# A selective scan on five engines: TensorE adds the even state's product before it makes the inputs of two pairs ahead, instead of after

## The chip, the core and the metric

The kernel runs on one core of a Trainium2 chip. The engines of that core work side by side and meet at semaphores: TensorE (PE in the profile; PEld is its weight loading), VectorE (DVE), ScalarE (ACT), GpSimd (POOL) and SyncE (SP, which here issues DMAs). The metric is the device time of one execution in microseconds (us): 4017.57 us, the median of three runs (4008.91 to 4026.52).

## The reference, cut to what matters

Two sequences of 2048 tokens and 2048 channels pass through a feed-forward block, a selective state-space scan and the feed-forward block again. The change lies in the scan:

```python
A  = -exp(A_log)                          # 2048 channels x 16 states
dt = softplus(dt_in @ dt_proj_w.T + dt_proj_b)
dA  = exp(dt[..., None] * A)              # decay of each channel, state and token
dBx = dt[..., None] * B[:, :, None, :] * x[..., None]   # input of each state
def step(h, inp):                         # token after token
    dA_t, dBx_t, C_t = inp
    h = dA_t * h + dBx_t
    y = einsum('bdn,bn->bd', h, C_t)      # sum over the 16 states
    return h, y
y = scan(step) + D * x
```

## The kernel before, in words

The program has four parts, one behind the other: feed-forward, projection, scan, feed-forward. The scan cuts the tokens into 8 chunks of 512 and the channels into 16 blocks of 128. One chunk and one block are a *step*: 128 steps, counted by `i` (a loop over pairs of chunks) and `j` (0 to 31 within a pair). A tile has 128 channels on the partitions and 512 tokens along the row. Below, a prime marks the next step: scan 4' is scan 4 of the step that follows.

In a step each of the 16 states `n` goes through these hands:

- ScalarE makes the decay of state `n` (L1362), up to eight states ahead.
- TensorE makes the inputs of two states at a time, a *pair* `p` (`make_inputs`, the matmuls in L1581): 16 small matmuls into `bx[p % 2]`, a PSUM tile of which there are two. The wait in front of them is for the scan of the second state that used this tile, four states earlier.
- VectorE runs the recurrence along the tokens for state `n` (`scan`, L1499); it waits for the decay, for the inputs, and for slots.
- GpSimd multiplies the scanned state by C (L1538): the product of state `n`, in one of four `ch` slots. A slot comes free when TensorE has added what was in it.
- TensorE adds the product to the step's sum in PSUM (`add`, the matmuls in L1607): four transposing matmuls. The wait in front of them is for the product.

Between these stand, once a step: on TensorE `start_sum` (L1592), `add_x` (L1600, behind add 3), `turn_u` (L1564, behind add 7) and `make_z` (L1558, in the pass n = 14, the projection for two steps on); on VectorE `make_dt` (L1480) in front of scan 5 and `make_u` (L1487) in front of scan 6, both for the next step; on ScalarE the three passes of the softplus (L1332, L1336, L1340), the first of which waits for `make_z` and the last of which `make_dt` waits for.

Each engine runs its own list in the order in which the program writes it, so the order of TensorE's list is the loop in `step` of the tensor block. In pass `n` (even) it makes the inputs of pair `n // 2 + 2`: for n = 0 pair 2 (states 4 and 5), and for n = 12 and 14 pairs 0 and 1 of the next step. These inputs wait for scan n + 1. "Inputs(14)" below means those made in pass 14.

Of the kernel before, what the change touches and what calls it, by code (L numbers as in the profile page):

```python
# [1197 lines left out]
def scan_program(nc, tag, s, x_in, normed, projected, x_out, f):  # L1198
# [7 lines left out]
    with ExitStack() as ctx:  # L1206
# [34 lines left out]
        def at(i, j):  # L1241

            return i * PAIR + j

        def used(i, j, n):

            return at(i, j) * S + n + 1
# [8 lines left out]
        def every(e, step):  # L1256

            with e.Fori(0, CHUNKS // 2 - 1, 1) as i:
                for j in range(PAIR):
                    step(i, j, PAIR)  # L1260
            for j in range(PAIR):
                step(CHUNKS // 2 - 1, j, PAIR - 1 - j)

        def chunk_of(i, j):

            return i * 2 + j // DT, j // DT % 2
# [276 lines left out]
        @block.tensor  # L1543
        def _(pe):
            pe.sem_inc(s["summed"], GSLOTS)
            pe.sem_inc(s["skip"], ONE)
            pe.sem_inc(s["x_used"], TWO)
            pe.sem_inc(s["u_turned"], ONE)
            pe.sem_inc(s["bx"], 2 * COUPLES)
            pe.wait_ge(s["const"], 80)  # L1550
            pe.wait_ge(s["zeroed"], 2)

            def make_z(i, j):

                c, par = chunk_of(i, j)
                pe.wait_ge(s["dt_in"], c * 16 + 16)
                pe.wait_ge(s["neg_dt"], at(i, j) + 1)
                PE.matmul(z[:, :], wdt[:, j % DT, :], dt_in[:, par, :], start=True, stop=True).then_inc(s["z"], 1)  # L1558

            def turn_u(i, j):  # L1560
                pe.wait_ge(s["u"], TWO + at(i, j) + 1)
                pe.wait_ge(s["u_time"], ONE + at(i, j))
                for a in range(NB):
                    mm = PE.transpose(turned_u[:, a * P:(a + 1) * P], u_sb[:, a * P:(a + 1) * P], ident[:, :])  # L1564
                mm.then_inc(s["u_turned"], 1)

            def make_inputs(i, j, p):

                c, par = chunk_of(i, j)
                if j % DT == 0:
                    pe.wait_ge(s["b_diag"], c * DIAGS + (p + 1) * 2 * NB)
                if p == 0:
                    pe.wait_ge(s["u_time"], ONE + at(i, j) + 1)
                pe.wait_ge(s["scan"], used(i, j, 2 * p + 1) + RSLOTS - XSLOTS)
                for a in range(NB):
                    for lane in range(2):
                        rows, first = slice(lane * LANES, (lane + 1) * LANES), lane * T + a * P  # L1580
                        mm = PE.matmul(bx[p % 2][:, first:first + P], u_time[rows, j % 2, a, :],  # L1581
                                       b_diag[rows, par, p, a, :, :].rearrange("p t e -> p (t e)"),
                                       start=True, stop=True)
                mm.then_inc(s["bx"], 1)

            def start_sum(i, j):

                h = j % 2
                pe.wait_ge(s["o_in"], at(i, j) + 1)
                pe.wait_ge(s["xn_d"], TWO + at(i, j) + 1)  # L1590
                for a in range(NB):
                    mm = PE.matmul(acc[h][:, a * P:(a + 1) * P], xn_d[:, a * P:(a + 1) * P], ident[:, :],  # L1592
                                   start=(a == 0), stop=False, is_transpose=True)
                mm.then_inc(s["skip"], 1)

            def add_x(i, j):

                h = j % 2
                pe.wait_ge(s["x_blk"][h], i * (PAIR // 2) * 16 + (j // 2) * 16 + 16)
                PE.matmul(acc[h][:, :], ident[:, :], x_blk[:, h, :, :].rearrange("p a c -> p (a c)"),  # L1600
                          start=False, stop=False).then_inc(s["x_used"], 1)

            def add(i, j, n):

                pe.wait_ge(s["scaled"], HSLOTS + used(i, j, n))
                for a in range(NB):
                    mm = PE.matmul(acc[j % 2][:, a * P:(a + 1) * P], ch[:, n % GSLOTS, a * P:(a + 1) * P], ident[:, :],  # L1607
                                   start=False, stop=(n == S - 1 and a == NB - 1), is_transpose=True)
                mm.then_inc(s["summed"], 1)

            def step(i, j, left):
                start_sum(i, j)
                for n in range(S):
                    p = n // 2 + 2
                    if n % 2 == 0 and (p < COUPLES or left >= 1):
                        make_inputs(i, j + p // COUPLES, p % COUPLES)
                    add(i, j, n)
                    if n == 3:
                        add_x(i, j)
                    if n == 7 and left >= 1:  # L1620
                        turn_u(i, j + 1)
                    if n == 14 and left >= 2:
                        make_z(i, j + 2)

            make_z(0, 0)
            turn_u(0, 0)
            for p in range(2):
                make_inputs(0, 0, p)
            make_z(0, 1)
            every(pe, step)  # L1630


# [80 lines left out]
```

## Time and profile before

| | |
|---|---|
| median of three runs | 4017.57 us (4008.91 to 4026.52) |
| the profiled execution | 4018.54 us, span 4016.7 us |
| TensorE matmul busy, weight loads busy | 3519.9 us (88%), 2551.8 us (64%) |
| VectorE busy | 3357.6 us (84%) |
| ScalarE, GpSimd busy | 2686.8 us, 2671.0 us |
| mean granted TensorE clock | 0.933 |

Busy times are sums of instruction spans. Instructions of one engine overlap by a little in the rows (a scan lasts 1.25 us and the next may start 1.17 us after it), so pace is read from the starts. A gap of under 150 ns between two instructions is not listed as idle. Matmul ends are modelled; starts of weight loads are not, so TensorE's order is followed by its weight loads.

### The profile page before, as it was taken

To read this page: it belongs to the slowest core of one execution; us is meant where nothing else is said; L and a number is where in the kernel's file an instruction comes from. 1 tells how busy PE (TensorE), PEld (TensorE's weight loads), DVE (VectorE), ACT (ScalarE), POOL (GpSimd) and SP (SyncE) were. 2 spreads that over 40 slices of the span, in tenths; PEclk is the share of its full clock that TensorE was granted. 3 is DMA by queue.
4 is the path that set the end of the run, shared out by engine and by line. 5 is a ranking of instruction groups with operands and counts; after the bars stand their busy time and mean duration, and the time that the engine had idled before them with its cause. 6 is when DMAs were issued, how large, how long until landed. Compare 5 with 4: busy or idle time off the path is not lost. (4 is left out here: it accounts for less than half of the span.)

```text
span 4016.7 us, 101818 instructions
## 1 busy us (share of the span) xinstructions
PE 3519.9 (88%) x33256; PEld 2551.8 (64%) x33256; DVE 3357.6 (84%) x5317; ACT 2686.8 (67%) x5414; POOL 2671.0 (66%) x2449
## 2 busy tenths in 40 slices
PE   8358757989999999999999999999999999852778
PEld 6222224567777777777777777877777777740222
DVE  7969126089999999999999999999999999787850
ACT  5744347767767777777776777777677777555434
POOL 0011110069999999999998999999999999301111
PEclk9669879989999999999999999999999999875989
DMA  9137379643122113213212312211321111650735
GB/s 323 70 95 189 92 206 368 217 97 71 41 45 62 52 35 80 51 39 66 62 41 46 73 41 53 62 52 35 73 59 40 39 40 36 202 197 16 211 97 138
DMA packets 362402, 382.84 MB, mean 95 GB/s; under 512 B 80781, under 2 KB 212493, under 8 KB 361613
## 3 DMA queue, kind: packets, MB, share of 16 engines
q1 hardware_dynamic: 238494, 237.80, 20.6%
q10 hardware_dynamic: 123440, 138.96, 12.3%
q8 instruction: 275, 4.51, 0.5%
q14 instruction: 193, 1.58, 0.1%
HBM read 240.91 MB, written 135.79 MB: 94 GB/s over the span
## 5 line engine op out<-in xcount | busy, mean ns | idle before, releaser
L1538 POOL TENSOR_TENSOR scan_ch<-scan_hs,scan_c_bc 128x512 f32<-128x512 f32 x2048 | 2531.1, 1282 | 202.5 <-DMA scan_c_bc<-projected 116.2
L1499 DVE TENSOR_TENSOR_SCAN scan_hs<-scan_decay,scan_h_last,scan_bx 128x512 f32<-128x512 f32 x2048 | 2439.3, 1258 | 36.4 <-PE scan_bx L1581 32.9
L1362 ACT ACTIVATE scan_decay<-scan_neg_dt,scan_a_pos 128x512 f32<-128x512 f32 x2048 | 1405.5, 711 | 0.2 <-DVE scan_hs L1499 0.2
L1581 PE MATMUL scan_bx<-scan_b_diag,scan_u_time 64*128 64x128 f32 x16384 | 1200.3, 286 | 25.7 <-DVE scan_hs L1499 20.2
L1607 PE MATMUL scan_acc<-scan_ident,scan_ch 128*128 128x128 f32 x8192 | 1193.6, 282 | 18.0 <-POOL scan_ch L1538 9.3
L1581 PEld LDWEIGHTS scan_bx<-scan_b_diag,scan_u_time 64*128 64x128 f32 x16384 | 1004.4, 189 | 291.0 <-DVE scan_hs L1499 155.1
L1607 PEld LDWEIGHTS scan_acc<-scan_ident,scan_ch 128*128 128x128 f32 x8192 | 886.2, 141 | 261.0 <-POOL scan_ch L1538 93.1
L459 POOL TENSOR_TENSOR ffn_mixed_rows<-ffn_mixed_rows,ffn_const 128x16 f32<-128x16 f32 x4 | 11.6, 2896 | 451.1 <-DVE ffn_mixed_rows L308 451.1
L1332 ACT ACTIVATE scan_ln1p<-scan_work 128x512 f32<-128x512 f32 x128 | 76.8, 600 | 314.0 <-PE scan_work L1558 314.0
L469 POOL TENSOR_TENSOR ffn_pre_blk<-ffn_const,ffn_ms 128x128 f32<-128x128 f32 x64 | 26.5, 417 | 349.7 <-PE ffn_xp L577 263.7
L593 PE MATMUL ffn_yp<-ffn_wb,ffn_xpT 128*128 128x512 f32 x512 | 250.1, 634 | 0.0
L745 ACT ACTIVATE ffn_y_sb<-ffn_yp 128x512 f32<-128x512 f32 x64 | 38.2, 597 | 217.8 <-issue 161.1
L1349 ACT ACTIVATE scan_u_time<-scan_turned_u 128x512 f32<-128x512 f32 x128 | 76.5, 597 | 159.5 <-PE scan_turned_u L1564 159.5
L763 ACT ACTIVATE ffn_mixed_rows<-ffn_op,ffn_ms_off 128x512 f32<-128x512 f32 x256 | 155.0, 689 | 36.0 <-PE ffn_op L615 35.9
L557 PE MATMUL ffn_turned<-ffn_hoff,ffn_const 128*128 128x256 f32 x8 | 4.8, 707 | 193.8 <-DVEq L943 193.8
L593 PEld LDWEIGHTS ffn_yp<-ffn_wb,ffn_xpT 128*128 128x128 f32 x512 | 100.5, 207 | 107.0 <-issue 104.0
L476 POOL TENSOR_TENSOR ffn_mix_blk<-ffn_const,ffn_ms 128x32 f32<-128x32 f32 x256 | 58.4, 260 | 153.1 <-PE ffn_op L615 153.1
L1387 ACT ACTIVATE scan_b_diag<-scan_lane_mask,scan_b_time 128x64 f32<-128x64 f32 x448 | 152.6, 341 | 0.0
L1558 PE MATMUL scan_work<-scan_dt_in,scan_wdt 65*128 65x512 f32 x256 | 132.5, 599 | 4.9 <-DVE scan_dt_in L1472 4.9
L1116 PE MATMUL project_tp<-project_const,project_xh 128*128 128x128 f32 x512 | 72.4, 303 | 68.5 <-ACT project_xh L194 44.0
L1600 PE MATMUL scan_acc<-scan_x_blk,scan_ident 128*128 128x512 f32 x256 | 131.9, 597 | 0.0
L1375 ACT ACTIVATE scan_h_last<-scan_hs,scan_keep_now 128x4 f32<-128x4 f32 x256 | 75.3, 294 | 83.8 <-DVE scan_hs L1499 79.4
(187 smaller groups left out, 3594.1 us busy)
## 6 DMA issues: line engine op xcount, KB each, us to landing
ffn_xh<-x_dram SPq DMA_DIRECT2D x32, 1024.0 KB, 6.1
x<-ffn_mixed_rows ACTq DMA_DIRECT2D x128, 256.0 KB, 3.9
project_xh<-x SPq DMA_DIRECT2D x32, 1024.0 KB, 8.0
normed<-project_xT ACTq DMA_DIRECT2D x8, 4096.0 KB, 20.0
scan_xn<-normed SPq DMA_DIRECT2D x128, 256.0 KB, 2.8
scan_x_blk<-x SPq DMA_DIRECT2D x128, 256.0 KB, 2.7
x<-scan_o_sb ACTq DMA_DIRECT2D x128, 256.0 KB, 2.2
ffn_xh<-x SPq DMA_DIRECT2D x32, 1024.0 KB, 6.4
```

The source lines that it names most:

```text
L593: mm = PE.matmul(yp[:, :], xpT[:, k * GT:(k + 1) * GT], wb[:, k, :], start=(k == 0), stop=(k == KB - 1))
L763: A.activation(mixed_rows[:, h * Q + r, :], op[r][:, :], ACT.Identity, bias=ms_off[:, r, bass.ds(n, 1)]).then_inc(s["o_out"], 1)
L1332: A.activation(ln1p[:, :], z[:, :], ACT.Abs).then_inc(s["soft"], 1)
L1349: A.activation(u_time[:, j % 2, :, :].rearrange("p a c -> p (a c)"), turned_u[:, :], ACT.Copy).then_inc(s["u_time"], 1)
L1362: A.activation(decay[:, n % RSLOTS, :], neg_dt[:, j % 2, :], ACT.Exp, scale=a_pos[:, j % DT, n:n + 1]).then_inc(s["decay"], 1)
L1387: A.activation(b_diag[:, par, p, a, :, e], lane_mask[:, :], ACT.Copy, scale=b_time[:, par, a, 2 * p + e:2 * p + e + 1]).then_inc(s["b_diag ...
L1499: V.tensor_tensor_scan(hs[:, n % HSLOTS, :], decay[:, n % RSLOTS, :], bx[n // 2 % 2][:, n % 2::2], h_last[:, j % DT, n:n + 1], ALU.mult, A ...
L1538: POOL.tensor_tensor(ch[:, n % GSLOTS, :], hs[:, n % HSLOTS, :], c_bc[:, par, n, :], ALU.mult).then_inc(s["scaled"], 1)
L1558: PE.matmul(z[:, :], wdt[:, j % DT, :], dt_in[:, par, :], start=True, stop=True).then_inc(s["z"], 1)
L1581: mm = PE.matmul(bx[p % 2][:, first:first + P], u_time[rows, j % 2, a, :], b_diag[rows, par, p, a, :, :].rearrange("p t e -> p (t e)"), st ...
L1600: PE.matmul(acc[h][:, :], ident[:, :], x_blk[:, h, :, :].rearrange("p a c -> p (a c)"), start=False, stop=False).then_inc(s["x_used"], 1)
L1607: mm = PE.matmul(acc[j % 2][:, a * P:(a + 1) * P], ch[:, n % GSLOTS, a * P:(a + 1) * P], ident[:, :], start=False, stop=(n == S - 1 and a ...
```

## The change

In the loop over the states of one step, the call that adds the product of state `n` moves ahead of the call that makes inputs. The work is the same; the lists of the other four engines do not change.

```diff
@@ -1612,9 +1612,9 @@
                 start_sum(i, j)
                 for n in range(S):
                     p = n // 2 + 2
+                    add(i, j, n)
                     if n % 2 == 0 and (p < COUPLES or left >= 1):
                         make_inputs(i, j + p // COUPLES, p % COUPLES)
-                    add(i, j, n)
                     if n == 3:
                         add_x(i, j)
                     if n == 7 and left >= 1:
```

The end of a step and the start of the next on TensorE, before: inputs(14), add 14, make_z (`scan_work`), add 15, start_sum (`scan_xn_d`), inputs(0'), and then add 0' and add 1' in one run of eight.

```order
L1577 REGISTER_ALU
L1581 MATMUL scan_bx<-scan_b_diag,scan_u_time 128x128 x8
L1605 REGISTER_ALU
L1607 MATMUL scan_acc<-scan_ident,scan_ch 128x128 x4
L1556 ISA
L1558 MATMUL scan_work<-scan_dt_in,scan_wdt 128x512
L1605 REGISTER_ALU
L1607 MATMUL scan_acc<-scan_ident,scan_ch 128x128 x4
L1592 MATMUL scan_acc<-scan_ident,scan_xn_d 128x128 x4
L1577 REGISTER_ALU
L1581 MATMUL scan_bx<-scan_b_diag,scan_u_time 128x128 x8
L1605 REGISTER_ALU
```

The same place now, from add 14 to inputs(0'):

```order
L1607 MATMUL scan_acc<-scan_ident,scan_ch 128x128 x4
L1577 REGISTER_ALU
L1581 MATMUL scan_bx<-scan_b_diag,scan_u_time 128x128 x8
L1556 ISA
L1558 MATMUL scan_work<-scan_dt_in,scan_wdt 128x512
L1605 REGISTER_ALU
L1607 MATMUL scan_acc<-scan_ident,scan_ch 128x128 x4
L1592 MATMUL scan_acc<-scan_ident,scan_xn_d 128x128 x4
L1605 REGISTER_ALU
L1607 MATMUL scan_acc<-scan_ident,scan_ch 128x128 x4
L1577 REGISTER_ALU
L1581 MATMUL scan_bx<-scan_b_diag,scan_u_time 128x128 x8
```

Add 14 has moved from behind inputs(14) to in front of it, and add 0' from behind inputs(0') to in front of it; make_z, add 15 and start_sum keep their order between the two.

In the middle of a step on TensorE, before: the inputs of a pair, then the two adds of the pair that is being summed as one run of eight, twice over.

```order
L1577 REGISTER_ALU
L1581 MATMUL scan_bx<-scan_b_diag,scan_u_time 128x128 x8
L1605 REGISTER_ALU
L1607 MATMUL scan_acc<-scan_ident,scan_ch 128x128 x8
L1577 REGISTER_ALU
L1581 MATMUL scan_bx<-scan_b_diag,scan_u_time 128x128 x8
L1605 REGISTER_ALU
L1607 MATMUL scan_acc<-scan_ident,scan_ch 128x128 x8
```

The same place now:

```order
L1607 MATMUL scan_acc<-scan_ident,scan_ch 128x128 x4
L1577 REGISTER_ALU
L1581 MATMUL scan_bx<-scan_b_diag,scan_u_time 128x128 x8
L1607 MATMUL scan_acc<-scan_ident,scan_ch 128x128 x4
L1605 REGISTER_ALU
L1607 MATMUL scan_acc<-scan_ident,scan_ch 128x128 x4
```

The inputs of a pair now stand between the adds of the even and the odd state; the odd add and the next even add follow each other.

## Rows read from the trace of the kernel before

**Rows 1.** Windows: 290 us in the middle of the scan; busy times by engine.
```profile
core 0: us, PE busy (x) PEld busy (x) DVE busy (x) ACT busy (x) POOL busy (x), PEclk, DMA share, GB/s
1510.00:1800.00 290.00, 289.12 (x2953) 231.97 (x2952) 289.56 (x262) 222.95 (x457) 285.31 (x232) 1.00 0.22 56
```
**Rows 2.** Timeline, VectorE: start, length; scan 6, and scan 6 a step later.
```profile
1881.05 1.27 DVE L1499 TENSOR_TENSOR_SCAN scan_hs<-scan_decay,scan_h_last,scan_bx 128x512 f32<-128x512 f32 x1
...
1901.12 1.27 DVE L1499 TENSOR_TENSOR_SCAN scan_hs<-scan_decay,scan_h_last,scan_bx 128x512 f32<-128x512 f32 x1
```
**Rows 3.** Timeline, VectorE: scans 15, 0', 2', 3', 4', then make_dt.
```profile
1891.61 1.25 DVE L1499 TENSOR_TENSOR_SCAN scan_hs<-scan_decay,scan_h_last,scan_bx 128x512 f32<-128x512 f32 x1
1892.78 1.25 DVE L1499 TENSOR_TENSOR_SCAN scan_hs<-scan_decay,scan_h_last,scan_bx 128x512 f32<-128x512 f32 x1
...
1895.12 1.25 DVE L1499 TENSOR_TENSOR_SCAN scan_hs<-scan_decay,scan_h_last,scan_bx 128x512 f32<-128x512 f32 x1
1896.30 1.25 DVE L1499 TENSOR_TENSOR_SCAN scan_hs<-scan_decay,scan_h_last,scan_bx 128x512 f32<-128x512 f32 x1
1897.58 1.28 DVE L1499 TENSOR_TENSOR_SCAN scan_hs<-scan_decay,scan_h_last,scan_bx 128x512 f32<-128x512 f32 x1
...
1898.77 0.68 DVE L1480 SCALAR_TENSOR_TENSOR scan_work<-scan_work,scan_ln1p 128x512 f32<-128x512 f32 x1
```
**Rows 4.** Timeline, TensorE weight loads: add 13, inputs(14) to inputs(0'), adds 0' and 1'.
```profile
1892.36 0.42 PEld L1607 LDWEIGHTS scan_acc<-scan_ident,scan_ch 128*128 128x128 f32 x4 [0.28 <-POOL scan_ch L1538]
1892.95 0.97 PEld L1581 LDWEIGHTS scan_bx<-scan_b_diag,scan_u_time 64*128 64x128 f32 x16 [0.17 <-DVE scan_hs L1499]
1894.04 0.42 PEld L1607 LDWEIGHTS scan_acc<-scan_ident,scan_ch 128*128 128x128 f32 x4
1894.43 0.30 PEld L1558 LDWEIGHTS scan_work<-scan_dt_in,scan_wdt 65*128 65x128 f32 x2
1894.97 0.14 PEld L1607 LDWEIGHTS scan_acc<-scan_ident,scan_ch 128*128 128x128 f32 x1 [0.24 <-POOL scan_ch L1538]
1895.40 0.36 PEld L1607 LDWEIGHTS scan_acc<-scan_ident,scan_ch 128*128 128x128 f32 x3 [0.29 <-issue]
1895.73 0.47 PEld L1592 LDWEIGHTS scan_acc<-scan_ident,scan_xn_d 128*128 128x128 f32 x4
1896.37 0.97 PEld L1581 LDWEIGHTS scan_bx<-scan_b_diag,scan_u_time 64*128 64x128 f32 x16 [0.17 <-issue]
1897.46 0.86 PEld L1607 LDWEIGHTS scan_acc<-scan_ident,scan_ch 128*128 128x128 f32 x8
```
**Rows 5.** Timeline, GpSimd: sixteen products (6 to 5'), and products 13, 14, 0'.
```profile
1882.40 19.77 POOL L1538 TENSOR_TENSOR scan_ch<-scan_hs,scan_c_bc 128x512 f32<-128x512 f32 x16 [0.31 <-DVE scan_hs L1499]
...
1891.04 1.28 POOL L1538 TENSOR_TENSOR scan_ch<-scan_hs,scan_c_bc 128x512 f32<-128x512 f32 x1
1892.28 1.27 POOL L1538 TENSOR_TENSOR scan_ch<-scan_hs,scan_c_bc 128x512 f32<-128x512 f32 x1
...
1894.74 1.26 POOL L1538 TENSOR_TENSOR scan_ch<-scan_hs,scan_c_bc 128x512 f32<-128x512 f32 x1
```
**Rows 6.** Timeline, ScalarE: first and last pass of the softplus.
```profile
1895.60 0.60 ACT L1332 ACTIVATE scan_ln1p<-scan_work 128x512 f32<-128x512 f32 x1 [2.40 <-PE scan_work L1558]
...
1898.08 0.62 ACT L1340 ACTIVATE scan_ln1p<-scan_ln1p 128x512 f32<-128x512 f32 x1
```
**Rows 7.** Waits, 800 to 3400 us: engine, line, awaited; sum us, times, longest.
```profile
DVE scan_hs L1499 <- PE scan_bx L1581: 32.7, 46, 6.0
DVE scan_u_sb L1487 <- DMA scan_xn<-normed: 20.9, 5, 4.6
...
POOL scan_ch L1538 <- PE scan_acc L1607: 5.9, 2, 3.7
```
**Rows 8.** Windows and timeline (weight loads) where a chunk starts: the clock at 0.50.
```profile
1840.50:1847.30 6.80, 6.38 (x42) 5.83 (x44) 5.05 (x5) 3.31 (x7) 6.69 (x6) 0.50 0.67 133
...
1840.92 1.78 PEld L1581 LDWEIGHTS scan_bx<-scan_b_diag,scan_u_time 64*128 64x128 f32 x16 [4.97 <-DVE scan_hs L1499]
1842.93 1.56 PEld L1607 LDWEIGHTS scan_acc<-scan_ident,scan_ch 128*128 128x128 f32 x8 [0.23 <-issue]
```

## The prediction

> **What bounds the kernel now.** I read the busy times of a stretch in the middle of the scan first. There VectorE is busy for 289.56 of 290 us and TensorE's matmuls for 289.12, but its weight loads only for 231.97 and GpSimd for 285.31 [rows 1]. Two engines look full, so the second look has to decide which of them sets the pace, and the third has to say how long each may be late.
>
> Second, VectorE's own starts. From one scan 6 to the next a step lasts 1901.12 - 1881.05 = 20.07 us [rows 2]. Scans follow each other 1.17 us apart (1891.61, 1892.78), but from scan 3' to scan 4' it is 1.28 (1896.30, 1897.58) [rows 3]: 0.11 us late, too short for a listed wait, yet VectorE does wait there.
>
> Third, TensorE's weight loads over the step boundary. Inputs(14) begin at 1892.95, when scan 15 has ended, and from there TensorE's list runs through without a free place: add 14 at 1894.04, make_z at 1894.43, add 15 from 1894.97, start_sum at 1895.73, inputs(0') at 1896.37 and the next add at 1897.46 [rows 4]. Scan 1' ended near 1895.2 (0.08 after scan 2' started, as scan 15 did after scan 0' [rows 3]), so inputs(0') did not start when their scan allowed it but when the list reached them. 1.21 us after their start scan 4' begins, at 1897.58. So once a step TensorE's list, from inputs(14) to inputs(0'), is on the path, with nothing in reserve: what is put into it there is paid by VectorE.
>
> GpSimd is not paced by TensorE. Once scan 6 has released it, it works sixteen products off without a pause, 19.77 us for 16, 1.24 each [rows 5]; it starts behind each scan and falls back by 0.07 a state, until make_dt and make_u let it catch up.
>
> **The change part by part.** Nothing is added or removed; TensorE issues the same matmuls and no DMA moves. What moves is the even add with its wait for a product. I follow it through the boundary just read.
>
> 1. The wait in front of add 14. It now heads the line, so inputs(14) no longer start at scan 15's end but behind product 14. That product ends at 1892.28 + 1.27 = 1893.55 [rows 5]. Add 13 began 0.04 after its product (1891.04 + 1.28 = 1892.32, add at 1892.36), so add 14 begins at 1893.59. From an add's first load to the inputs behind it, it is 0.59 us (1892.36 to 1892.95) [rows 4]. Inputs(14) then start at 1894.18 instead of 1892.95: +1.23.
>
> 2. Make_z. It followed inputs(14) by 1.48 us, with add 14 between; now it follows them directly, by the 1.09 that inputs take (1892.95 to 1894.04) [rows 4]. 1894.18 + 1.09 = 1895.27 instead of 1894.43: +0.84. Add 15 and start_sum stand behind make_z as before, and their products are ready (product 15 ends before 1894.8); they move by the same 0.84.
>
> 3. Add 0' stands in front of inputs(0'). Product 0' ends at 1896.00 [rows 5], and start_sum would be at 1896.57, so this add does not wait; it takes its own time, half of the 0.86 of eight loads, 0.43 [rows 4]. Inputs(0') start at 1896.37 + 0.84 + 0.43 = 1897.64: +1.27.
>
> 4. Scan 4' starts 1.21 behind them, at 1898.85 instead of 1897.58: +1.27.
>
> Is any of it given back later in the step? Make_dt, scan 5, make_u and scan 6 follow scan 4' on VectorE one by one, so scan 6' is 1.27 late, product 6' with it, and product 14' comes eight unbroken products later. The loop closes through GpSimd: 20.07 + 1.27 = 21.34 us a step. The 0.11 that VectorE waits already is part of the same path and hides nothing.
>
> Make_z's 0.84 reaches make_dt by way of the softplus: its last pass ends at 1898.08 + 0.62 = 1898.70 [rows 6], would end at 1899.54, and make_dt cannot start before 1898.77 + 1.27 = 1900.04 anyway [rows 3]. Covered by scan 4', with 0.5 to spare; without that cover it would cost nearly its 0.84, as make_dt now starts 0.07 behind that pass.
>
> The other seven couples of a step get the same coupling: scan n + 4 may not start before product n's end plus 0.04 + 0.59 + 1.21 = 1.84 us. For n = 12 the product ends at 1891.04 and some hundredths, which gives 1892.9 for scan 0' against 1892.78: 0.1 late. For n = 14, 1893.55 + 1.84 = 1895.39 against 1895.12 for scan 2': 0.27 late. Both come earlier in the same step, GpSimd has products in hand meanwhile, and the path to scan 4' runs beside them. They are no extra terms: VectorE merely takes part of the 1.27 in three places. Early in the step (n = 6 to 10) GpSimd is less far behind and nothing waits; for n = 2 and 4 make_dt and make_u lie between and give the inputs over a microsecond.
>
> Bounds of the price. No row shows an add that waits in front of inputs at this place. Least: if TensorE's list had room at the boundary after all, the 0.27 at scan 2' alone would remain. Most: each of the two moved adds costs one more change from an add to inputs (0.17 idle in rows 4), 1.27 + 0.34 = 1.61. I take 1.27, since every piece of it is a spacing of this very place. Below nothing it could only go if inputs were ready earlier, and step 1 has them later.
>
> How many steps pay. There are 128 steps, so 127 boundaries. At some VectorE waits for something else anyway: five times make_u waits for a transfer of xn, 20.9 us in all, and among the 46 listed waits of scans for inputs are some of up to 6.0 us [rows 7], where chunks begin. A delay of 1.27 in scan 4' disappears in a later arrival of the transfer. I leave out eight boundaries, the five and three more: 119 x 1.27 = 151 us. The profiled execution took 4018.54 us; 4018.54 + 151 = 4169.7, forecast **4170 us**. The runs' median, 4017.57, is 1 us below that execution and inside its own spread.
>
> **The rivals.**
>
> *TensorE's free time takes it up.* Weight loads fill 231.97 of 290 us, so a fifth of TensorE is free [rows 1], and a wait of under a microsecond in front of an add could vanish in it: 4018 us. Against it: that free time lies in the middle of the step, in gaps of 0.2 to 0.3 us before inputs and adds, and none of it between 1892.95 and 1897.46 [rows 4]. The Trainium skill, "Perfetto Trace Analysis", section "Identifying the Most-Contended Engine", says that the matmuls' busy time is no good measure of how full TensorE is and that the weight loads' share is a better one. By that rule TensorE has room here and the sum would be nil; the average in the row agrees with it, but the place that decides is full by both measures.
>
> *Only the coupling costs.* If the list at the boundary closes up by itself, 0.27 a step stays: 127 x 0.27 = 34 us, 4053 us. For it: loads of add 15 already slip in while make_z runs (0.14 at 1894.97). Against it: the other three loads waited until 1895.40.
>
> *The other side: faster.* The adds free the `ch` slots and finish sums earlier, TensorE spends its gaps before inputs on an add, inputs come no later than needed. Then the 0.11 at scan 4' goes in 127 steps, 14 us, with GpSimd's 5.9 us of waits for adds [rows 7]: 4018.5 - 20 = 3999 us. It decides if product n ends before scan n + 1. It does so nowhere in these rows: product 14 ends at 1893.55, scan 15 at 1891.61 + 1.25 = 1892.86.
>
> *The clock.* Where a chunk begins TensorE was idle for 4.97 us and then ran at 0.50, the lower of its two levels (1.2 GHz); inputs took 1842.93 - 1840.92 = 2.01 us there, not 1.09 [rows 8]. If the new gaps brought that on in one step out of four, the 5.3 us from product 14 to scan 4' (1893.55 to 1898.85), nearly all TensorE's, would double: 32 x 5.3 = 170 us more, about 4340 us. Against it: new gaps are under 1 us each, and gaps of 0.3 in a full stretch go with 1.00 [rows 1].
>
> **How the numbers follow.** The loop through product 14 and scan 4': 0.82. Taken up by free time: 0.05. Only the coupling: 0.06. Faster: 0.03. The clock: 0.04. About 0.5% (20 us) is what a measurement of this kernel can tell from no change, so: faster 0.03, the same 0.05, slower 0.92. The range: at the top 127 x 1.45 = 184 us, between the price taken and the most, 4203; at the bottom a little over half the price, 119 x 0.7 = 83, 4102. The least price, 4053, and the clock stay outside.
>
> **What would show it.** Right: step length near 21.3 us from scan 6 to scan 6'; scan 4' more than 2 us behind scan 3', with a listed wait for `scan_bx` in nearly every step, at some 120 us or more in all; inputs(14) 0.6 us behind add 14's first load, which starts at the end of product 14; VectorE's busy share of the scan near 94%; GpSimd listed as waiting for scans before more products than one a step. Wrong in step 1: add 14 starts well before product 14's end of the old trace, counted from scan 6. Wrong in step 3: inputs(0') less than 4 us behind add 14. Wrong in the closing of the loop: scan 4' late, but scan 6 to scan 6' still near 20.1 us.

## The result: 3.6% slower, and the profile after

The changed kernel takes 4162.87 us in the median of four runs (4145.55 to 4164.55), the kernel before 4020.03 us in its four runs by then; the ratio is 1.0359, 95% interval 1.0329 to 1.0388. That is 143 us more where 151 were forecast; 4163 lies inside the range. The profiled execution of the changed kernel took 4145.55 us with a span of 4143.8, 127.1 us more than the span before, and is the fastest of its four runs.

First the windows, 290 us in the middle of the scan of the changed kernel, with the columns of [rows 1]:

```profile
core 0: us, PE busy (x) PEld busy (x) DVE busy (x) ACT busy (x) POOL busy (x), PEclk, DMA share, GB/s
1560.00:1850.00 290.00, 277.51 (x2776) 219.12 (x2777) 275.51 (x246) 211.69 (x434) 269.15 (x218) 1.00 0.19 50
```

VectorE is down from 289.56 to 275.51 us of 290 (95%), and so is every other engine. None is full any more: a loop through several engines sets the pace.

Next VectorE's timeline in the changed kernel, the counterpart of [rows 2] and [rows 3]: scan 6, then scans 2', 3', 4', and scan 6'.

```profile
1929.88 1.27 DVE L1499 TENSOR_TENSOR_SCAN scan_hs<-scan_decay,scan_h_last,scan_bx 128x512 f32<-128x512 f32 x1
...
1944.21 1.28 DVE L1499 TENSOR_TENSOR_SCAN scan_hs<-scan_decay,scan_h_last,scan_bx 128x512 f32<-128x512 f32 x1
1945.41 1.25 DVE L1499 TENSOR_TENSOR_SCAN scan_hs<-scan_decay,scan_h_last,scan_bx 128x512 f32<-128x512 f32 x1
1947.67 1.28 DVE L1499 TENSOR_TENSOR_SCAN scan_hs<-scan_decay,scan_h_last,scan_bx 128x512 f32<-128x512 f32 x1 [1.01 <-PE scan_bx L1581]
...
1951.22 1.27 DVE L1499 TENSOR_TENSOR_SCAN scan_hs<-scan_decay,scan_h_last,scan_bx 128x512 f32<-128x512 f32 x1
```

Scan 6 to scan 6' is 1951.22 - 1929.88 = 21.34 us, the forecast figure. Scan 4' comes 2.26 us behind scan 3' (1.28 before) and is now listed as waiting 1.01 us for its inputs.

TensorE's weight loads of the changed kernel at the same boundary: add 14, inputs(14), make_z, add 15 in two parts, start_sum, add 0', inputs(0'). Compare [rows 4].

```profile
1942.41 0.42 PEld L1607 LDWEIGHTS scan_acc<-scan_ident,scan_ch 128*128 128x128 f32 x4 [0.37 <-POOL scan_ch L1538]
1943.00 0.97 PEld L1581 LDWEIGHTS scan_bx<-scan_b_diag,scan_u_time 64*128 64x128 f32 x16 [0.17 <-issue]
1944.09 0.30 PEld L1558 LDWEIGHTS scan_work<-scan_dt_in,scan_wdt 65*128 65x128 f32 x2
1944.63 0.14 PEld L1607 LDWEIGHTS scan_acc<-scan_ident,scan_ch 128*128 128x128 f32 x1 [0.24 <-issue]
1945.06 0.36 PEld L1607 LDWEIGHTS scan_acc<-scan_ident,scan_ch 128*128 128x128 f32 x3 [0.29 <-issue]
1945.39 0.47 PEld L1592 LDWEIGHTS scan_acc<-scan_ident,scan_xn_d 128*128 128x128 f32 x4
1945.83 0.47 PEld L1607 LDWEIGHTS scan_acc<-scan_ident,scan_ch 128*128 128x128 f32 x4
1946.46 0.97 PEld L1581 LDWEIGHTS scan_bx<-scan_b_diag,scan_u_time 64*128 64x128 f32 x16 [0.17 <-issue]
```

Add 14 now waits for product 14 (POOL, 0.37). Behind it no wait for another engine is listed; what idle time there is stands as "issue", for which the view shows no releaser. The starts follow each other by 0.59 to inputs(14), 1.09 to make_z, 2.37 to inputs(0'), 1.21 to scan 4'. Each is the spacing that the prediction took from [rows 3] and [rows 4].

GpSimd's timeline of the changed kernel, for [rows 5]: it is released by scan 6, works on through product 14 (the first of the pair in the second row), and pauses after fourteen products.

```profile
1931.23 17.30 POOL L1538 TENSOR_TENSOR scan_ch<-scan_hs,scan_c_bc 128x512 f32<-128x512 f32 x14 [0.49 <-DVE scan_hs L1499]
...
1941.09 2.50 POOL L1538 TENSOR_TENSOR scan_ch<-scan_hs,scan_c_bc 128x512 f32<-128x512 f32 x2
1949.03 1.28 POOL L1538 TENSOR_TENSOR scan_ch<-scan_hs,scan_c_bc 128x512 f32<-128x512 f32 x1 [0.51 <-DVE scan_hs L1499]
```

Product 6 starts at 1931.23 and product 14 at 1941.09, 1.23 us each, as before. The product that starts at 1949.03 is that of the late scan 4': GpSimd has run out of work and waits 0.51 us, which it did not do at this place before.

Last the waits of the changed kernel from 800 to 3550 us (sum, times, longest), for [rows 7]:

```profile
PEld scan_acc L1607 <- POOL scan_ch L1538: 278.5, 630, 9.0
POOL scan_ch L1538 <- DVE scan_hs L1499: 205.1, 386, 3.2
...
DVE scan_hs L1499 <- PE scan_bx L1581: 146.9, 132, 10.5
```

Scans wait for inputs 132 times (128 steps), 146.9 us in all against 32.7 in [rows 7]. GpSimd waits for scans about three times a step.

Two cheap views locate the cost from here on: the ratio, and the step length. One row gives the latter, the first and last start of thirteen make_u in the middle of the scan; their distance over 12 is a step. The kernel before, then the changed one (duration min/median/max in ns, first to last start):

```profile
L1487 DVE TENSOR_TENSOR scan_u_sb<-scan_work,scan_xn x13: 665/666/668, 1531.9 to 1772.9; 128x512 f32<-128x512 f32 x13
L1487 DVE TENSOR_TENSOR scan_u_sb<-scan_work,scan_xn x13: 662/665/668, 1564.1 to 1820.3; 128x512 f32<-128x512 f32 x13
```

That is 20.08 and 21.35 us: +1.27. The starts are given to 0.1 us, so a step length read in this way is good to about 0.01.

### The profile page after: what moved, and what is told of

It is laid out like the page before. It is cut to its first block and busy times, and to the rows that moved or that the text cites. A ratio compares the mean times of both kernels' runs of the same rounds, so it can differ in the third digit from the quotient of the medians.

```text
span 4143.8 us, 101818 instructions
## 1 busy us (share of the span) xinstructions
PE 3561.5 (86%) x33256; PEld 2549.6 (62%) x33256; DVE 3392.9 (82%) x5317; ACT 2692.1 (65%) x5414; POOL 2681.8 (65%) x2449
## 5 line engine op out<-in xcount | busy, mean ns | idle before, releaser
L1499 DVE TENSOR_TENSOR_SCAN scan_hs<-scan_decay,scan_h_last,scan_bx 128x512 f32<-128x512 f32 x2048 | 2474.7, 1264 | 155.9 <-PE scan_bx L1581 146.9
L1607 PE MATMUL scan_acc<-scan_ident,scan_ch 128*128 128x128 f32 x8192 | 1289.1, 283 | 132.7 <-POOL scan_ch L1538 92.9
L1607 PEld LDWEIGHTS scan_acc<-scan_ident,scan_ch 128*128 128x128 f32 x8192 | 895.4, 141 | 497.1 <-POOL scan_ch L1538 283.3
L1558 PE MATMUL scan_work<-scan_dt_in,scan_wdt 65*128 65x512 f32 x256 | 145.3, 649 | 4.9 <-DVE scan_dt_in L1472 4.9
```

The source lines that it names most:

```text
L1499: V.tensor_tensor_scan(hs[:, n % HSLOTS, :], decay[:, n % RSLOTS, :], bx[n // 2 % 2][:, n % 2::2], h_last[:, j % DT, n:n + 1], ALU.mult, A ...
```

## Experiments

The theory: once a step, TensorE's list from add 14 (or inputs(14)) to inputs(0') is on the path, and the change puts 1.23 - 0.39 + 0.43 us into it. The rivals: every moved add costs alike; or only an add that really waits costs anything. The kernel before was measured again beside these runs: its median is 4018.84 us beside the first four runs on record (the three single moves and the wait), 4019.61 beside the next four (make_z and xn), 4020.17 beside the last two (adds 2 to 10, and both moves together).

### Only add 0, only add 14, only the six adds between

Three kernels, shown in one cut against the kernel before; they differ in the line that sets `early` (the conditions of the other two stand behind it):

```diff
+                    early = n == 0        # n == 14;  2 <= n <= 12 and n % 2 == 0
+                    if early:
+                        add(i, j, n)
                     if n % 2 == 0 and (p < COUPLES or left >= 1):
                         make_inputs(i, j + p // COUPLES, p % COUPLES)
-                    add(i, j, n)
+                    if not early:
+                        add(i, j, n)
```

> Only add 0 moves in front of its inputs; the other seven pairs stay as before. Theory (TensorE's list at the step boundary is on the path): product 0' is ready, so only the add's own 0.43 us enters in front of inputs(0'); step 20.07 + 0.43 = 20.50 us, 119 to 127 steps, +51 to +55 us, ratio 1.013. Rival 'every pair pays alike' (each of the eight moved adds holds its inputs back by the same amount): one eighth of the measured +143 us, +18 us, ratio 1.004. Rival 'only waits cost' (an add that has nothing to wait for is free): 0, ratio 1.000.

Measured: 4067.62 us, ratio 1.0116 (1.0088 to 1.0144).

> Only add 14 moves. Theory: inputs(14) wait for product 14 (+1.23 us) but add 14 no longer stands between them and make_z (-0.39), so the list arrives 0.84 later at inputs(0'); step 20.91 us, +100 to +107 us, ratio 1.025 to 1.027. With the add-0 run this must sum to the whole change. Rival 'every pair pays alike': +18 us, 1.004. Rival 'only waits cost': this pair alone has the long wait on the path, so nearly all of +143 us, 1.036.

Measured: 4104.47 us, ratio 1.0216 (1.0187 to 1.0244).

> Adds 2, 4, 6, 8, 10 and 12 move, adds 0 and 14 stay. Theory: pairs up to 10 cost nothing worth a measurement; inputs(12) wait for product 12 (it ends near 1891.08 in the old trace: add at 1891.12, inputs 1891.71, add 13 at 1892.80 instead of 1892.36), which pushes inputs(14) back by 0.44; step 20.51 us, +52 to +56 us, ratio 1.013. Rival 'every pair pays alike': six eighths of +143, +107 us, 1.027. Rival 'only waits cost' at the boundary: 0, since neither boundary add waits more, ratio 1.000.

Measured: 4065.06 us, ratio 1.0111 (1.0077 to 1.0146). The thirteen make_u of the three kernels, in this order:

```profile
L1487 DVE TENSOR_TENSOR scan_u_sb<-scan_work,scan_xn x13: 661/666/668, 1561.4 to 1807.4; 128x512 f32<-128x512 f32 x13
L1487 DVE TENSOR_TENSOR scan_u_sb<-scan_work,scan_xn x13: 662/665/667, 1549.7 to 1800.7; 128x512 f32<-128x512 f32 x13
L1487 DVE TENSOR_TENSOR scan_u_sb<-scan_work,scan_xn x13: 661/665/668, 1551.9 to 1798.0; 128x512 f32<-128x512 f32 x13
```

Steps of 20.50, 20.92 and 20.51 us; expected were 20.50, 20.91 and 20.51. The totals fell short of what was expected, most of all for add 14: +49 us (51 to 55 expected), +86 (100 to 107) and +46 (52 to 56). The price of a step came as expected, so the shortfall lies outside this stretch; the part on the chunk starts shows where that of the changed kernel lies. Add 0 waits for nothing and still costs its 0.42, so 'only waits cost' falls; the eight adds do not pay alike. Adds 0 and 14 together give 0.42 + 0.84 = 1.26, the whole change. The 0.43 of the six between is not on top of it in the changed kernel: there add 14 waits for product 14 anyway, and what pushes the list back ahead of that wait disappears in it. With add 14 moved alone it waits 0.80 us for its product, in the changed kernel 0.37, so 0.43 went there. The row of the former:

```profile
1902.21 0.42 PEld L1607 LDWEIGHTS scan_acc<-scan_ident,scan_ch 128*128 128x128 f32 x4 [0.80 <-POOL scan_ch L1538]
```

### Adds 2 to 10 without add 12

```diff
+                    early = 2 <= n <= 10 and n % 2 == 0
```

> Adds 2, 4, 6, 8 and 10 move, adds 0, 12 and 14 stay: it tells whether add 12 alone made the cost of the run with adds 2 to 12. Theory: inputs(10) behind product 10 push inputs(12) back by 0.36, and what is left of it in front of inputs(14) is 0.09 us; step 20.17 us, +11 us, ratio 1.003. Rival 'all six of those pairs shared the 0.43': five sixths of it, step 20.43, +38 us, ratio 1.0095.

Measured: 4030.28 us, ratio 1.0029 (1.0012 to 1.0045).

```profile
L1487 DVE TENSOR_TENSOR scan_u_sb<-scan_work,scan_xn x13: 664/665/668, 1533.9 to 1775.9; 128x512 f32<-128x512 f32 x13
```

242.0 / 12 = 20.17, +0.09. Five of the eight moves cost almost nothing; by the difference to the third run (0.43), add 12 made nearly all of its cost. That the list has free places behind the five, in which their delay is taken up before the boundary, is the reading that fits.

### The wait without the move

```diff
+                    if n == 14:
+                        pe.wait_ge(s["scaled"], HSLOTS + used(i, j, n))
                     if n % 2 == 0 and (p < COUPLES or left >= 1):
```

> The order of before, and one more wait on TensorE: for product 14, in front of inputs(14); no add moves. Theory: inputs(14) start near 1893.6 instead of 1892.95, and add 14, make_z and the rest follow as before: +0.65 us, or up to +0.81 if the change of operand costs its 0.17 behind the wait; step 20.72 to 20.88 us, +77 to +103 us, ratio 1.019 to 1.026. Rival 'every pair pays alike': +18 us at most, 1.004. Rival 'free time takes it up': 0, 1.000.

Measured: 4089.67 us, ratio 1.0183 (1.0149 to 1.0218): +71 us, where 77 to 103 were expected. Its make_u, and its weight loads from add 13 to inputs(14):

```profile
L1487 DVE TENSOR_TENSOR scan_u_sb<-scan_work,scan_xn x13: 664/665/668, 1548.9 to 1798.4; 128x512 f32<-128x512 f32 x13
...
1896.87 0.42 PEld L1607 LDWEIGHTS scan_acc<-scan_ident,scan_ch 128*128 128x128 f32 x4 [0.28 <-POOL scan_ch L1538]
1898.17 0.98 PEld L1581 LDWEIGHTS scan_bx<-scan_b_diag,scan_u_time 64*128 64x128 f32 x16 [0.88 <-DVE scan_hs L1499]
```

The step is 20.79 us, +0.71. Inputs(14) now come 1.30 us behind add 13 instead of 0.59 [rows 4], +0.71 as well: what the list loses there VectorE loses, to the hundredth. (The view names VectorE as the releaser, but the wait that was added is for GpSimd: product 14 starts at 1896.76 and takes 1.28 us, so it ends 0.13 us before inputs(14) start, and scan 15 had ended 0.8 us before.) TensorE had no free time at this place to take it up. The Trainium skill, "Perfetto Trace Analysis", section "Identifying the Most-Contended Engine", judges TensorE's room by the weight loads' share (and by the arithmetic done), not by the matmuls' busy time. By the weight loads' share the changed kernel has more room than before, 219.12 of 290 us against 231.97, and it is slower; an average share is no price for a wait at one place.

### Make_z out of the list

```diff
-                    if n == 14 and left >= 2:
+                    if n == 10 and left >= 2:
                         make_z(i, j + 2)
```

> The order of before, but make_z is issued in the pass n = 10 instead of n = 14, so that it no longer stands between add 14 and add 15. Theory (the list from inputs(14) to inputs(0') is what scan 4' waits for, in before too): the list shortens by 0.86 us, the 0.11 of scan 4' (0.27 in the last 32 steps) goes, step 19.96 us everywhere; -15 to -20 us, ratio 0.995 to 0.996. Rival 'VectorE alone is the bound in before': step 20.08, ratio 1.000.

Measured: 4000.27 us, ratio 0.9958 (0.9947 to 0.9970).

> The changed kernel with make_z in pass 10. Theory: behind product 10 the list add 10, inputs(10), make_z, adds 11 and 12, inputs(12), adds 13 and 14, inputs(14), add 15, start_sum, add 0', inputs(0') runs without a gap and puts scan 4' some 0.74 us behind its earliest start: step 20.6 to 20.7 us instead of 21.35, +65 to +75 us on before, ratio 1.016 to 1.019. Rival 'the waits for products alone cost, whatever stands behind them': the step stays at 21.3 us, ratio 1.036.

Measured: 4090.57 us, ratio 1.0180 (1.0163 to 1.0198). The make_u of the two:

```profile
L1487 DVE TENSOR_TENSOR scan_u_sb<-scan_work,scan_xn x13: 675/684/691, 1533.8 to 1773.1; 128x512 f32<-128x512 f32 x13
L1487 DVE TENSOR_TENSOR scan_u_sb<-scan_work,scan_xn x13: 661/667/672, 1558.4 to 1806.4; 128x512 f32<-128x512 f32 x13
```

Steps of 19.94 and 20.67 us. The first shows that the kernel before was itself waiting for this list: the 0.11 at scan 4', too short for a listed wait, was real; 0.14 a step came back by moving make_z out. An earlier make_z also brings the softplus forward, which make_dt waits for, but that is hardly where the gain lies. The scans of this run from scan 6 to scan 4', and scan 4' alone:

```profile
1919.34 17.68 DVE L1499 TENSOR_TENSOR_SCAN scan_hs<-scan_decay,scan_h_last,scan_bx 128x512 f32<-128x512 f32 x15
...
1935.76 1.27 DVE L1499 TENSOR_TENSOR_SCAN scan_hs<-scan_decay,scan_h_last,scan_bx 128x512 f32<-128x512 f32 x1
```

Scan 4' starts 16.42 us behind scan 6, where it was 16.53 before (1897.58 - 1881.05 [rows 2, rows 3]): that is the 0.11. Make_dt starts 1.17 behind scan 4' (at 1936.93), where it was 1.19.

The second run, make_z in pass 10 of the changed kernel, has the expected step, but at another place than the expectation named. VectorE's timeline of that kernel, ten scans and then five:

```profile
1934.72 11.86 DVE L1499 TENSOR_TENSOR_SCAN scan_hs<-scan_decay,scan_h_last,scan_bx 128x512 f32<-128x512 f32 x10
1947.15 5.97 DVE L1499 TENSOR_TENSOR_SCAN scan_hs<-scan_decay,scan_h_last,scan_bx 128x512 f32<-128x512 f32 x5 [0.57 <-PE scan_bx L1581]
```

The ten are scans 6 to 15; the wait is at scan 0', for inputs(12), which stand behind make_z in that list. Scan 4' runs without a listed wait. Here a list that is late as a whole is paid at the first scan that needs something from it.

### What was given back at the chunk starts

127 boundaries at 1.27 us are 161 us; the two profiled spans differ by 127.1. In the changed kernel make_u waits for xn once, 0.9 us, instead of five times, 20.9 us [rows 7]. SP's queue says why those waits were there. The kernel before, where a chunk starts (start, length of the issue, count):

```profile
1154.10 0.53 SPq L1032 DMA_DIRECT2D scan_dt_in<-projected  x1
1154.81 20.62 SPq L1037 DMA_DIRECT2D scan_b_time<-projected  x8
1175.77 1.70 SPq L1278 DMA_DIRECT2D scan_xn<-normed  x1
...
1179.68 0.35 SPq L1278 DMA_DIRECT2D scan_xn<-normed  x1
```

Eight loads of B, read element by element, hold the queue for 20.62 us, and the xn of two steps wait behind them. The loads start in the first microseconds of a chunk's first step, and the late xn (the first behind them, issued at 1175.77) is for make_u in the second: two of the delayed scans 4 lie between, and each makes that use 1.27 later. The make_u in question in the kernel before, then the loads of B and the same make_u in the changed one:

```profile
1184.36 0.69 DVE L1487 TENSOR_TENSOR scan_u_sb<-scan_work,scan_xn 128x512 f32<-128x512 f32 x1 [4.53 <-DMA scan_xn<-normed]
...
1169.18 18.88 SPq L1037 DMA_DIRECT2D scan_b_time<-projected  x8
...
1196.68 0.67 DVE L1487 TENSOR_TENSOR scan_u_sb<-scan_work,scan_xn 128x512 f32<-128x512 f32 x1
```

Counted from the start of the loads, that make_u could have run at 25.02 us before (1184.36 - 4.53 - 1154.81) and runs at 27.50 in the changed kernel: 2.48 later, twice the price of a boundary. At the two later chunk starts where make_u waited (4.64 and 4.06 us) the difference is 2.5 as well; the other two of the five waits (4.61 and 3.02) lie in the first chunk. The rest of the 4.53 us went because xn came sooner: the loads of B held the queue for 18.88 us at this place, not 20.62. Why they were quicker is not shown. To test whether the give-back stands at these waits, xn for the third step of a chunk is issued ahead of the loads of B (`load_xn` is the first part of `load`, split off):

```diff
                 c, par = chunk_of(i, j)
                 d = j % DT
-                load(i, j)
+                load(i, j, left >= DT - 1 and d == 2)   # True: its xn was issued already
+                if left >= DT and d == 1:
+                    load_xn(i, j + 1)
                 if left >= DT and d % 2 == 1 and d // 2 < 1 + S // C_PIECE:
```

> The order of before on TensorE; on SP's queue the load of xn for the third step of a chunk is issued ahead of the loads of B for the next chunk, instead of behind them. Theory (the changed kernel gave back some 30 us at chunk starts because its make_u came later than a late xn, which before waited for): the five waits of make_u for xn (20.9 us) go, and with them the stretches at the lower clock behind them; step length in the middle unchanged at 20.08; -20 to -29 us, ratio 0.993 to 0.995. Rival 'what was given back has another source': the waits move to the next transfer, 0, ratio 1.000.

Measured: 3996.61 us, ratio 0.9949 (0.9935 to 0.9963). In this kernel make_u waits for xn once (sum, times, longest):

```profile
DVE scan_u_sb L1495 <- DMA scan_xn<-normed: 2.9, 1, 2.9
```

> The changed kernel (all eight even adds in front) with the same early load of xn as the run before it. Theory: there is little left to give back here, so it gains under 10 us against the changed kernel (4155 to 4163 us, ratio to before 1.034 to 1.036), and its distance to the run with the early load and the old order is 150 to 161 us, nearer to the full 127 x 1.27 than the 143 measured between the two kernels. Rival 'another source': both gain alike, the distance stays at 143 us.

Measured: 4154.58 us, ratio 1.0337 (1.0322 to 1.0352). The distance between the two is 158 us in the medians, and their profiled spans (4152.7 and 3990.9 us) are 161.8 apart, against the 161 of 127 x 1.27. The early load gave the kernel before 23 us, which is clear of noise, and the changed kernel 8, which is not: its runs from 4152.05 to 4157.12 lie inside those without the early load (4145.55 to 4164.55). So with the waits for xn gone the change costs nearly its 127 x 1.27. That rests on the spans of single executions; between the medians, 143 and 158, the spread of the runs leaves it open.

The Trainium skill, "DMA: Bandwidth & Descriptors", section "Issuing engines are not separate DMA queues", says that the time to initiate a DMA is usually small beside the DMA itself. Here a load of B held the queue for 2.6 us in the mean, beside 10.5 us from issue to landing (the median of the eight), and eight in a row held back for 20.62 us what stood behind them. What counted was the order in one queue.

### Both kernels beaten

Make_z in pass 10 and the early load of xn, in the order of before:

> The order of before with both moves: make_z in pass 10 and the early load of xn. Theory: one shortens every step, the other the chunk starts, so they add: -19 and -23 us, about 3978 us, ratio 0.990 to 0.991, step 19.96. Rival: the shorter step meets the late transfers again (as the changed kernel's longer one missed them), 3990 us or more, ratio 0.993 or more.

Measured: 3971.77 us (3966.44 to 3984.48, six runs), ratio 0.9896 (0.9876 to 0.9915): 1% faster than the kernel before, 4.6% faster than the changed one. That is 48 us less than the kernel before, where 42 were expected. Windows of this kernel, the columns as above:

```profile
1510.00:1800.00 290.00, 288.39 (x2965) 233.50 (x2965) 290.00 (x264) 220.95 (x456) 287.54 (x234) 1.00 0.20 51
```

VectorE is busy for 290.00 of 290 us, and its scans follow each other by the 1.17 of [rows 3] from scan 6 to scan 4' as well (fifteen take 17.66 us from 1680.03 on). So in this stretch VectorE sets the pace, and a shorter list on TensorE has nothing more to give.

## Why the prediction was right, and where a term was off

**The price of a boundary.** Forecast 1.27 us, measured 1.27 (21.35 - 20.08). Step 1: inputs(14) 0.59 behind add 14, which starts 0.05 after product 14. Step 2: make_z 1.09 behind them. Step 3: add 0' adds its 0.43 without a listed wait. Step 4: scan 4' 1.21 behind inputs(0'). The runs with add 0 alone and add 14 alone separate the 0.43 and the 0.84, and the wait by itself (0.71) shows that the wait is not all of it. That the loop closes through GpSimd is shown by scan 6 to scan 6' and by the unbroken products 6 to 14.

Two readings in the prediction were not so, and neither changes the sum. It has inputs(14) of the kernel before start when scan 15 has ended. They start 0.59 us behind add 13 [rows 4], the same spacing as behind add 14 in the changed kernel, and add 13 had waited for product 13 (0.28, POOL); scan 15 had ended 0.09 before. So the list ran behind a product before too, with the scan close by, and the 1.23 of step 1 is the spacing of one product to the next. The prediction also calls the boundary full by both measures. By the weight loads it is not (the columns of [rows 1]):

```profile
1892.95:1897.46 4.51, 4.51 (x48) 3.57 (x47) 4.51 (x4) 2.11 (x5) 4.51 (x5) 1.00 0.00 2
```

That is 79%, the share of the whole stretch (80%), and [rows 4] list gaps of 0.24, 0.29 and 0.17 us there. No share shows that there is nothing in reserve at this place. The runs do: each delay put in front of this list was paid, and the same gaps stand in the changed kernel.

**Where VectorE pays.** Scan 4' would have come 2.55 us behind scan 3' (1898.85 - 1896.30 in the prediction) if it paid alone; it is 2.26. The rest is paid ahead of it: counted from scan 6, scan 2' starts 14.33 us later (1944.21 - 1929.88), where it was 14.07 before [rows 2, rows 3]. That is 0.26, the 0.27 of the part on the other couples, and as it said, no extra term.

**How many steps pay: the term that was mis-sized.** Eight boundaries were left out, 10 us. Between the two profiled executions 161 - 127 = 34 us were given back, between the medians 161 - 143 = 18. Most of it was in sight in [rows 7], the 20.9 us of waits for xn, of which 0.9 is left. I counted one boundary, 1.27 us, for each such wait, but two delayed scans 4 lie between the loads of B and the use of that xn, so 2.5 us vanish at the place shown; and that xn comes sooner where the loads of B are quicker was no term of mine. The test with the early load bears out the place: in the medians it leaves 161 - 158 = 3 us. It was partly luck that the total came within 8 us: the eight boundaries were a guess of the right kind and too small, and against the profiled execution, from which the sum started, 151 stands against 127.

**The clock.** The rival did not happen: 1.00 in the window above. At one chunk start it went the other way. In the 28 us around the wait at 1184.36 in the kernel before, and in the 34 us around the same place in the changed one:

```profile
1172.00:1200.00 28.00, 23.38 (x227) 19.44 (x225) 22.21 (x21) 15.00 (x28) 22.08 (x19) 0.88 0.44 96
1169.00:1203.00 34.00, 32.49 (x320) 25.63 (x319) 31.97 (x29) 24.18 (x45) 31.03 (x26) 1.00 0.42 72
```

The mean granted clock was 0.88, with 0.50, the lower level, from 1188 to 1192 us after TensorE's weight loads had stood idle for 4.85 us. In the changed kernel it is 1.00: without the long wait for xn TensorE does not fall idle there. It is not so at every chunk start: from 1884 to 1892 us, where the one wait for xn of the changed kernel lies, its clock was 0.83. How much of the give-back is the clock's and how much the wait's was not separated.

**Open.** The other three runs of the changed kernel are 17 to 19 us slower than the profiled one. Without a trace of one of them it stays open which part of the program that is, and with it which of the two give-backs, 34 or 18 us, is the usual one. The single moves fell short of their totals as well (add 14 by some 20 us); their waits for xn also shrank (20.9 us to 10.8 with add 14), but their shortfall was not taken apart.

## What to carry to other kernels

Before work or a wait is moved in an in-order engine's list, find the one stretch of the list that has no free place and see whether it ends in something that the bounding engine waits for: there the delay was paid in full here, while the same move elsewhere cost almost nothing (add 14 0.84 us a step, adds 2 to 10 0.09 together). A start-to-start spacing that is a tenth of a microsecond longer than its neighbours, below what is listed as a wait, can be the sign of such a stretch. And what a slower step costs is not the price times the steps where transfers are late anyway.

## What was not expected of the hardware

- TensorE's 0.17 us in front of inputs is not a wait for a scan, though [rows 4] name one there: it stands in the changed kernel too, where the scan had long been done (1943.00 and 1946.46, "issue"). In [rows 4] and in the rows of the changed kernel it stands in front of all four inputs.
- Eight loads of B from rows to columns, 4 KB each, held the issuing queue for 20.62 us, 2.6 us each in the mean.
- GpSimd's pace of 1.23 us a product, the mean of fourteen, was the same in the kernel in which VectorE stands still for about 1 us a step.
